# A four-layer block on one core: the first expert layer by sorted token-expert pairs instead of all experts densely

**Trace summary.** The page is one execution under the profiler, slowest core; times in us unless marked ns, Lnnn a source line. Parts: engine busy times, 40 slices in busy tenths (PEclk is TensorE's granted clock), DMA queues, the critical chain, the costliest instruction groups (busy, mean ns, idle before and its releaser), DMA issues.

```text
span 1302.6 us, 17070 instructions
## 1 busy us (share of the span) xinstructions
PE 945.6 (73%) x4876; PEld 717.8 (55%) x4876; DVE 1002.9 (77%) x2033; ACT 572.0 (44%) x670; POOL 729.5 (56%) x406
## 2 busy tenths in 40 slices
PE   2634445678989868888888586888887779995436
PEld 1223335346767753666776444677766457783326
DVE  3289998539999997699999994999999934447411
ACT  1532220366565614755655246565661342232332
POOL 3099992039998503599983031999882341111324
PEclk9655556769999977799999876899998679997569
DMA  3211110023131100231220003132213121100011
GB/s 127 66 55 59 62 51 1 0 83 93 54 96 54 42 1 3 81 97 52 93 85 12 1 0 99 49 97 64 80 40 110 37 68 38 32 16 0 23 52 53
DMA packets 49510, 69.18 MB, mean 53 GB/s; under 512 B 4893, under 2 KB 35086, under 8 KB 49328
## 3 DMA queue, kind: packets, MB, share of 16 engines
q1 hardware_dynamic: 47264, 64.44, 16.7%
q0 software_dynamic: 2192, 4.10, 0.9%
HBM read 62.07 MB, written 9.75 MB: 55 GB/s over the span
## 4 chain that ended last, share of the span: by engine, by line
PE 39%; DVE 31%; issue 13%; POOL 6%; ACT 3%; DVEq 2%; DMA 1%; ACTq 0%; POOLq 0%
PE pm L972 12%; DVE acc L1330 8%; PE pz L1003 7%; PE pw L987 7%; DVE big L1314 5%; POOL big L497 5%; DVE x L1358 2%; PE pw L799 2%; DVE act_s L1344 2%; PE pw L810 1%; PE pz L827 1%; ACT sg L744 1%; PE pm L799 1%; PE pm L946 1%; DVE chan L1131 1%
## 5 line engine op out<-in xcount | busy, mean ns | idle before, releaser
L497 POOL TENSOR_TENSOR big<-chan,b_rep 128x512 f32<-128x512 f32 x256 | 516.4, 2053 | 158.0 <-DVE chan L1144 88.7
L1314 DVE TENSOR_TENSOR_SCAN big<-big 128x1024 f32<-128x1024 f32 x128 | 332.9, 2601 | 16.5 <-POOL big L497 9.6
L1003 PE MATMUL pz<-consts_s,big 128*128 128x128 f32 x1024 | 183.2, 322 | 153.2 <-DVE big L1314 86.5
L1003 PEld LDWEIGHTS pz<-consts_s,big 128*128 128x128 f32 x1024 | 137.8, 163 | 202.8 <-DVE acc L1330 86.8
L1330 DVE SCALAR_TENSOR_TENSOR acc<-pz,c_tok,acc 128x256 f32<-128x256 f32 x512 | 213.7, 467 | 7.2 <-PE pz L1003 7.0
L744 ACT ACTIVATE sg<-pm,b_s 112x512 f32<-112x512 f32 x192 | 127.9, 687 | 196.0 <-PE pm L972 195.2
L972 PE MATMUL pm<-x_hi,w_lo 128*112 128x512 f32 x384 | 172.7, 450 | 31.9 <-DVE act_s L1344 17.9
L987 PE MATMUL pw<-w_s,act_s 112*128 112x128 f32 x1536 | 182.0, 275 | 2.0 <-DVE act_s L1344 2.0
L987 PEld LDWEIGHTS pw<-w_s,act_s 112*128 112x128 f32 x1536 | 179.2, 192 | 6.3 <-issue 2.6
L734 ACT ACTIVATE big<-chan,neg_a 128x1024 f32<-128x1024 f32 x128 | 141.6, 1143 | 93.4 <-DVE big L1314 91.7
L1344 DVE SCALAR_TENSOR_TENSOR act_s<-pm,b_s,sg 112x512 f32<-112x512 f32 x192 | 138.3, 739 | 50.6 <-ACT sg L744 50.6
(11 more groups left out here) (228 smaller groups left out, 1115.3 us busy)
## 6 DMA issues: line engine op xcount, KB each, us to landing
b_rep<-bT_scratch SPq DMA_DIRECT2D x64, 512.0 KB, 5.5
w_s<-in_w SPq DMA_DIRECT2D x33, 336.0 KB, 3.2
w_s<-in_w SPq DMA_DIRECT2D x32, 168.0 KB, 3.2
dispatch_scratch<-big POOLq DMA_DIRECT2D x1, 2064.0 KB, 9.2
big<-dispatch_scratch SPq DMA_DIRECT2D x8, 258.0 KB, 3.1
xt<-in_x SPq DMA_DIRECT2D x4, 512.0 KB, 6.1
x<-in_x SPq DMA_DIRECT2D x4, 512.0 KB, 4.9
out_y<-rows SPq DMA_DIRECT2D x4, 512.0 KB, 3.4
```

The costliest lines, as they stand in the source:

```text
L497: last = nc.gpsimd.tensor_tensor(bx[:, 2 * nn + h, b * HALF:(b + 1) * HALF], dtu[:, h, b * HALF:(b + 1) * HALF], b_rep[:, slot, b * HALF:( ...
L1003: last = nc.tensor.transpose(pz[:, q % 2, tt * DI + h * P:tt * DI + (h + 1) * P], hs[:, 2 * nn + h, (2 * q + tt) * P:(2 * q + tt + 1) * P] ...
L1314: V.tensor_tensor_scan(hs[:, m, :], dA[:, m, :], bx[:, m, :], 0.0, ALU.mult, ALU.add)\
```

**Old kernel.**

- median of 3 runs: 1301.3 us (1299.5 to 1302.23)
- profiled execution, its own time: 1305.36 us
- its span: 1302.6 us
- TensorE matmul busy: 945.6 us (73%)
- VectorE busy: 1002.9 us (77%)
- ScalarE busy: 572.0 us (44%)
- GpSimd busy: 729.5 us (56%)
- DMA, mean: 53 GB/s

**Task.**

```python
x = x + mamba(layernorm(x), ...)           # 256 channels, 16 states, scan over 1024 tokens
x = x + ffn(layernorm(x), ...)             # the layer that is changed
x = x + linear_attention(layernorm(x), ...)
x = x + moe(layernorm(x), ...)             # 8 experts, capacity 1024, top 1
...
# ffn: E = 8, I = 336, H = 128, TOP_K = 2
route = x @ router_w
w, sel = jax.lax.top_k(route, TOP_K)
w = jax.nn.softmax(w, axis=-1)
cw = jnp.zeros((T, E)).at[jnp.arange(T)[:, None], sel].add(w)
for e in range(E):
    h = x @ W1[e] + b1[e]                  # 128 -> 672
    a, g = jnp.split(h, 2, axis=-1)
    act = a * jax.nn.silu(g)
    out = out + cw[:, e:e + 1] * (act @ W2[e] + b2[e])
```

**Change tried.** In the first expert layer, each token now goes through its own two experts. In the stage between loops VectorE ranks the 2048 token-expert pairs of a batch by expert, gives every pair a row in at most 23 tiles of 128 rows (each tile belongs to one expert), and makes a list of the tiles' experts. GpSimd scatters the tokens to their rows in a scratch tensor in HBM by 16 indirect DMAs. In the loop, in groups of four tiles a turn, the tokens are loaded and transposed; SyncE reads the tile's expert from the list into a register and loads that expert's W1 and W2 into a ring of four slots. The matmuls take fp32 weights and tokens as they are, 128 tokens at a time; the biases are added by matmuls in bf16 over three parts. The outputs go to a second scratch tensor, GpSimd gathers each token's two rows by 16 indirect DMAs after its loop, and VectorE adds them with their weights. The loops over turns are written out instead of running in a hardware loop. The matmul that added b2 by token, the transposition of the expert weights and the splits of W1 and of the tokens are gone; `diff` of the attention moves from GpSimd to VectorE.

```diff
+    NTL = 2 * T // P + E - 1
+    GRP = 4
+    NG = -(-NTL // GRP)
+    RING = 4
...
+    xs_dram = nc.dram_tensor("token_scratch", (NTL * P, D), F32, kind="Internal").ap()
+    ys_dram = nc.dram_tensor("expert_scratch", (NTL * P, D), F32, kind="Internal").ap()
...
+        def group(g):
+
+            return range(g * GRP, min(g * GRP + GRP, NTL)) if g is not None and 0 <= g < NG else range(0)
...
+            def tokens(g):
+                if k is None or not group(g):
+                    return
+                if g == 0:
+                    sp.wait_ge(xs_scattered, (k + 1) * 2 * NT * 16)
+                if k * NG + g >= 2:
+                    sp.wait_ge(xgT_done, k * NG + g - 1)
+                n = len(group(g))
+                sp.dma_start(xg[:, g % 2, 0:n, :],
+                             xs_dram[g * GRP * P:(g * GRP + n) * P].rearrange("(j p) d -> p j d", p=P))\
+                    .then_inc(xg_loaded[g % 2], 16)
...
+            def weights(s):
+                if k is None or not 0 <= s < NTL:
+                    return
+                q = k * NTL + s
+                if s == 0:
+                    sp.wait_ge(emap_ready, k + 1)
+                if q >= RING:
+                    sp.wait_ge(o_done, q - RING + 1)
+                e = sp.value_load(emap[0:1, s:s + 1], min_val=0, max_val=E - 1)
+                sp.dma_start(w1_s[:, q % RING, :], w1[bass.ds(e, 1)].rearrange("o h i -> (o h) i"))\
+                    .then_inc(w_loaded[q % RING], 16)
+                sp.dma_start(w2_s[:, q % RING, :, :], w2[bass.ds(e, 1)].rearrange("o (j p) d -> p (o j) d", p=IC))\
+                    .then_inc(w_loaded[q % RING], 16)
+
+            def outputs(g):
+                if k is None or not group(g):
+                    return
+                if g == 0 and k >= 1:
+                    sp.wait_ge(gathered, k * 2 * NT * 16)
+                    sp.wait_ge(yo_stored[0], loads_of_group(k - 1, NG - 2))
+                    sp.wait_ge(yo_stored[1], loads_of_group(k - 1, NG - 1))
+                n = len(group(g))
+                sp.wait_ge(yo_ready, k * NG + g + 1)
+                sp.dma_start(ys_dram[g * GRP * P:(g * GRP + n) * P].rearrange("(j p) d -> p j d", p=P),
+                             yo[:, g % 2, 0:n, :]).then_inc(yo_stored[g % 2], 16)
+
+            def states(e, nn):
+                if i is None or e is None:
+                    return
+                slot_ = 2 * (e % 2) + nn
+
+                sp.wait_ge(bx_ready, (i * E + e) * SCANS + 2 * nn + 2)
+                sp.dma_start(b_rep[:, slot_, :],
+                             bT_dram[i:i + 1, 2 * e + nn:2 * e + nn + 1, :].rearrange("o n t -> (o n) t")
+                             .to_broadcast([P, T])).then_inc(b_loaded[slot_], 16)
+
             def turn(new, old):
-                if new is None:
-                    return
-                e, ee = new
-                if i is not None:
-                    for nn in range(2):
-                        slot = 2 * ee + nn
-
-                        sp.wait_ge(bx_ready, (i * E + e) * SCANS + 2 * nn + 2)
-                        sp.dma_start(b_rep[:, slot, :],
-                                     bT_dram[bass.ds(i, 1), bass.ds(e * 2 + nn, 1), :]
-                                     .rearrange("o n t -> (o n) t").to_broadcast([P, T]))\
-                            .then_inc(b_loaded[slot], 16)
-                if k is not None:
-
-                    sp.wait_ge(w1_split, 2 * (k * E + e) + 2)
-                    sp.dma_start(w1_s[:, :], w1[bass.ds(e + 1, 1)].rearrange("o h i -> (o h) i"))\
-                        .then_inc(w1_loaded, 16)
-
-                    sp.wait_ge(w2_done, (k * E + e) * NB + 2)
-                    sp.dma_start(w2_s[:, ee, :, :], w2[bass.ds(e, 1)]
-                                 .rearrange("o (j p) d -> p (o j) d", p=IC)).then_inc(w2_loaded[ee], 16)
+                g = E if new is None else new
+                states(new, 0)
+                if g == 0:
+                    for s in range(RING):
+                        weights(s)
+                    tokens(0)
+                states(new, 1)
+                tokens(g + 1)
+                for s in range(GRP):
+                    weights(RING + GRP * g + s)
+                    if s == 1:
+                        outputs(g - 1)
...
+        def dispatch(pool, i):
+
+            pool.wait_ge(slot_ready, i + 1)
+            pool.wait_ge(xn_ready["ffn"], i + 1)
+            if i == 0:
+                pool.wait_ge(xs_zeroed, 32)
+            else:
+                pool.wait_ge(xg_loaded[0], loads_of_group(i - 1, NG - 2))
+                pool.wait_ge(xg_loaded[1], loads_of_group(i - 1, NG - 1))
             alone(pool)
-            nc.gpsimd.tensor_tensor(one_pass(low), whole, high, ALU.subtract).then_inc(done, 1)
+            for t in range(NT):
+                for c in range(2):
+                    nc.gpsimd.indirect_dma_start(
+                        out=xs_dram, out_offset=bass.IndirectOffsetOnAxis(ap=slot[:, c, t:t + 1], axis=0),
+                        in_=xn[:, t, :], in_offset=None, bounds_check=NTL * P - 1, oob_is_err=False)\
+                        .then_inc(xs_scattered, 16)
+
+        def gather(pool, k):
+
+            pool.wait_ge(yo_stored[0], loads_of_group(k, NG - 2))
+            pool.wait_ge(yo_stored[1], loads_of_group(k, NG - 1))
+            alone(pool)
+            for t in range(NT):
+                for c in range(2):
+                    nc.gpsimd.indirect_dma_start(
+                        out=got[:, c, t, :], out_offset=None, in_=ys_dram,
+                        in_offset=bass.IndirectOffsetOnAxis(ap=slot[:, c, t:t + 1], axis=0),
+                        bounds_check=NTL * P - 1, oob_is_err=False).then_inc(gathered, 16)
...
             turns(pool, turn)
+            if k is not None:
+                gather(pool, k)
...
+            def silu(g):
+                if k is None:
+                    return
+                for s in group(g):
+                    q = k * NTL + s
+                    act.wait_ge(gu_done, q + 1)
+                    if q >= 2:
+                        act.wait_ge(act_ready, q - 1)
+                    S.activation(sg[:, q % 2, :, :], gate_of(q), ACT.Silu).then_inc(silu_ready, 1)
...
             def turn(new, old):
-                decays(old, (0, 1, 2))
-                silu(old, 0)
-                silu(old, 1)
-                silu(old, 2)
-                silu(old, 3)
-                decays(old, (3,))
-                silu(old, 4)
-                silu(old, 5)
+                if old is None:
+                    tokens(0)
+                else:
+                    decays(old, (0, 1))
+                    outputs(old - 1)
+                    decays(old, (2,))
+                    silu(old)
+                    tokens(old + 1)
+                    decays(old, (3,))
...
+            def tokens(g):
+                if k is None or not group(g):
                     return
-                e, ee = new
-                tb, jj = c // NJ, c % NJ
-                if c == 0:
-                    pe.wait_ge(w1_split, 2 * (k * E + e) + 2)
-                pe.wait_ge(act_ready, (k * E + e) * CH + c + 1)
-                for part in range(2):
-
-                    for n, (w, x_) in enumerate(((w1_lo, x1_hi), (w1_hi, x1_lo), (w1_hi, x1_hi))):
-                        last = mm(pm[0:IC, 2 * (c % 2) + part, :],
-                                  one_pass(w[:, ee, part * I + jj * IC:part * I + (jj + 1) * IC]),
-                                  one_pass(x_[:, tb * HALF:(tb + 1) * HALF]), start=(n == 0), stop=(n == 2))
-                last.then_inc(ag_ready, 1)
-
-            def down(new, tb):
-                if k is None or new is None:
+                pe.wait_ge(xg_loaded[g % 2], loads_of_group(k, g))
+                if k * NG + g >= 1:
+                    pe.wait_ge(xgT_ready, k * NG + g)
+                for j in range(len(group(g))):
+                    last = nc.tensor.transpose(pw[:, 1, j * P:(j + 1) * P], xg[:, g % 2, j, :], ident)
+                last.then_inc(xgT_done, 1)
+
+            def gate_up(g, j):
+                if k is None or j >= len(group(g)):
                     return
-                e, ee = new
-                if tb == 0:
-                    pe.wait_ge(w2_loaded[ee], (k * (E // 2) + half(e, ee) + 1) * 16)
-                pe.wait_ge(out_used, (k * E + e) * NB + tb + 1)
-                pe.wait_ge(act_ready, (k * E + e) * CH + (tb + 1) * NJ + 2)
-                for t in range(NT // NB):
+                s = g * GRP + j
+                q = k * NTL + s
+                r = q % RING
+                pe.wait_ge(w_loaded[r], (q // RING + 1) * 32)
+                if j == 0:
+                    pe.wait_ge(xgT_ready, k * NG + g + 1)
+                if s == 0:
+                    pe.wait_ge(sel_ready, k + 1)
+                if q >= 2:
+                    pe.wait_ge(act_ready, q - 1)
```

(191 more changed lines are left out.)

242 lines of the change are left out of this document (120 added, 122 removed).

**Predicted.** VectorE was taken to bound the three mixed stages, TensorE the last. Mixed stages go from 195 to 186 us, three times (27 us), the last from 127 to 103 (24 us): 51 us gained, 1251 us, range 1200 to 1305.

**Outcome.** The edit cost 2.3% of the run time.

The kernel after the change took 1331.63 us, the median of 4 runs (1328.12 to 1332.53), against 1301.76 us before (4 runs): a ratio of 1.0226, with a 95% interval of 1.0202 to 1.025. It is 2.3% slower.

The account below looks back on a forecast made before the run.

Parts of the forecast that it names:

- The gather's size: Behind each mixed stage: 16 indirect transfers at 1.14 us each, of which about 10 us show.
- what a mixed loop had to give: Mixed stage of 195 us becomes 166 us: 140 states alone, 18 new VectorE work, some 8 stalls.
- The last stage: Experts alone: tiles 60 us, gather and combine 28 us, scatter and first tile 15 us: 103 against 127.
- State rows behind weights: In each mixed stage, state rows stand behind weight loads in one queue: some 8 us of stalls.
- Tokens ahead of the first scan: Between stages, tokens must be loaded, transposed and multiplied before the first scan: 10 us.
- The scatters lay under other work between the loops: Between stages, a slot chain and 16 scatters are added, mostly under existing work.
- The rival named for a slower kernel: Clock near 0.52, TensorE over 20 us a turn, mixed stages 205 us, 1325 us total; chance of slower 0.18.

**Why the prediction was wrong.**

**The outcome and its main cause.** In what follows a mixed loop holds the state scans of one batch and the experts of another, and is taken from VectorE's first to its last scan; the norm is VectorE's first statistics of the next stage; the weighings are the 16 instructions in which VectorE adds the gathered expert rows. The forecast was 51 us faster, to 1251 us; measured were 30 us slower. The main cause of the slower kernel is the way back of the expert rows: 16 indirect gathers a batch, 1.3 us each of GpSimd's time, issued after its last scan input, while little else is left to do. VectorE waited 14.3 us for them behind the first mixed loop, and the other two look the same; behind the last expert stage 22.2 us passed from the first gather to the first weighing. With one gather in place of 16 (which leaves 15 of 16 blocks of rows out of the sum) the kernel took 1270.6 us, 61 us less than the changed kernel and 31 less than the one before: this term alone is larger than the loss. Moving the gathers ahead of GpSimd's last products did not help (1347.6 us, each loop 20 us longer), so it is their work and not only their place. A place where GpSimd is idle, under the work of the next stage, and fewer, larger gathers were not tried. The Trainium skill, in DMA: Bandwidth & Descriptors, SWDGE vs HWDGE vs iDMA, says that transfers issued from GpSimd have their descriptors computed by its own cores; the trace agrees, with GpSimd busy 1.0 us and idle 0.3 us for each gather.

**The gather's size was not the mistake.** The forecast let 10 us of it show behind a mixed loop. The stretch from last scan to norm grew by 15.9 us, of which 4.4 are the weighings: 11.5 us show. In the last stage 28 us were forecast for gather and weighings, and 26.8 us passed from the first gather to the norm. The main cause of the slower kernel was thus in the forecast, at about its size; what made the forecast wrong is the gain that was set against it.

**The step that failed: what a mixed loop had to give.** The forecast took 195 us for a mixed loop and 140 us for states alone, and put the change at 166 us, 29 saved. VectorE's timeline before the change, first and last scan of the loop with states alone and of the first mixed loop:

```profile
66.59 2.28 DVE L1314 TENSOR_TENSOR_SCAN big<-big 128x1024 f32<-128x1024 f32 x1
205.65 2.28 DVE L1314 TENSOR_TENSOR_SCAN big<-big 128x1024 f32<-128x1024 f32 x1
...
282.96 2.28 DVE L1314 TENSOR_TENSOR_SCAN big<-big 128x1024 f32<-128x1024 f32 x1
453.81 2.27 DVE L1314 TENSOR_TENSOR_SCAN big<-big 128x1024 f32<-128x1024 f32 x1
```

The window of 195 us began 21 us ahead of the first scan and ended 3 us after the last; from first to last scan a mixed loop took 170.9 us. The window of 140 us began 13.6 us ahead of the first scan and ended 12.7 us ahead of the last, so it matched the 139.1 us of that loop only by its length. The room was 31.8 us and not 55. After the change the loop takes 153.9 us and 4.4 us of weighings behind it, 158.3, which is even less than the 166 forecast; but that saves 12.6 us and not 29. The three mixed loops together saved 36 us and not 87: this is 51 of the 81 us between forecast and result. It would have been seen by taking both windows between the same two events.

**The last stage: the window again, and the tiles.** The forecast set 103 us against a window of 127 us: 60 for 23 tiles, 28 for gather and weighings, 15 for the scatters and the first tile ahead of it. From the first expert matmul to the norm the stage had taken 120.1 us and not 127. The 28 and the 15 came true (26.8 and 14.7 us); the tiles did not: from the first expert matmul to the first gather 74.6 us passed. In all the last stage gained 4 us and not 24.

The forecast had read 24 narrow expert matmuls in 2.68 us, and so 1.6 us of TensorE for a tile; its sum then took 2.6 us a tile, with no working beside it. The reading was low: the trace holds an fp32 matmul of this kind as two records. After the change 138 products of the first expert layer were issued a batch and 276 records stand there, while the bf16 ones stand once; the 384 narrow matmuls a batch that the forecast counted before the change were 192 issued. TensorE's timeline in the last expert stage after:

```profile
1120.61 0.42 PE L1093 MATMUL pm<-xgT,w_s 128*112 128x128 f32 x2
1120.87 0.22 PE L1094 MATMUL pm<-sel,bias_s 72*112 72x128 bf16 x1
1120.93 0.88 PE L1107 MATMUL pw<-w_s,act_s 112*128 112x128 f32 x6
1121.65 0.22 PE L1108 MATMUL pw<-bias_s,sel 72*128 72x128 bf16 x1
```

A pair of product and bias matmul takes 0.32 us (1120.61 to 1120.93, at a granted clock of 1.00 from 1110.9 to 1122.3 us), the second layer of a tile 0.78 us (1120.93 to 1121.71, where the next work starts): 6 x 0.32 + 0.78 = 2.7 us, and 0.14 for the transposition, 65 us for 23 tiles. The first tiles ran slower, as the same pairs at the start of the stage and the window of that stretch show:

```profile
1097.94 0.71 PE L1093 MATMUL pm<-xgT,w_s 128*112 128x128 f32 x2
1098.56 0.71 PE L1093 MATMUL pm<-xgT,w_s 128*112 128x128 f32 x2
...
1097.30:1104.20 6.90, 6.90 (x37) 6.90 (x37) 0.56 (x1) 1.70 (x2) 0.93 (x1) 0.54 0.04 14
```

A pair takes 0.61 us there, at a granted clock of 0.54, near the lower of its two levels, and TensorE had been idle for 13.7 us shortly before; that adds some 3 us. From the last matmul to the first gather another 3.5 us pass, and the rest are short waits. With 69.1 of 74 us busy TensorE sets this stage.

**State rows behind weights: right, and about as large as said.** The forecast gave 8 us a loop to it. The first rows of a turn are issued only when the ring slot of the fourth tile is free. SyncE's and GpSimd's timelines in the first mixed loop after:

```profile
291.66 0.33 SPq L423 DMA_DIRECT2D w_s<-in_w  x1
292.04 1.77 SPq L444 DMA_DIRECT2D b_rep<-bT_scratch  x2
...
299.71 14.44 POOL L597 TENSOR_TENSOR big<-chan,b_rep 128x512 f32<-128x512 f32 x8 [16.55 <-DMA b_rep<-bT_scratch]
```

With the rows issued ahead of the weights the loops lost 3 to 6 us each, and the kernel took 1304.0 us, 28 us less and level with the kernel before. So this is the second cause. With one gather and early rows together it took 1252.0 us, 80 us less, against 61 and 28 alone: nearly separate costs.

**Tokens ahead of the first scan: right for two loops of three.** Forecast were 10 us a mixed loop, measured 8.1, 7.7 and 16.6. With the first two scans moved ahead of the tiles the first scan came as early as before the change, so the tiles are what it waits for; but the loops grew by more than was won, and the kernel took 1343.9 us. Ahead of the third loop the token load goes out late. It stands in SyncE's program behind a store, issued at 813.8 us, and eight weight loads:

```profile
822.21 0.41 SPq L408 DMA_DIRECT2D xg<-token_scratch  x1
...
829.46 1.11 PE L1073 MATMUL pw<-consts_s,xg 128*128 128x128 f32 x4 [19.37 <-DMA xg<-token_scratch]
```

GpSimd's first product had begun at 820.07 us; in the first mixed loop the token load went out at 271.6 us, within 1 us of the first product. The scatters lay under other work between the loops, as said: one scatter in place of 16 brought 5 us in all, and these in the last stage, where the 15 us forecast for scatters and first tile were right in sum. There too the token load stands in SyncE's order behind the store and the weights.

**The sum of the misses.** 51 us in the mixed loops, 20 in the last stage, 5 where the gather behind the mixed loops was a little longer than said, 2 ahead of the first scans: 78 of the 81 us.

**The rival named for a slower kernel was the wrong one, though its time (1325 us) came near.** It was a granted clock near 0.52 and mixed loops of 205 us. The clock in the mixed loop was 0.81, against 0.94 before in the same stretch, and the loop became 17 us shorter. That its time came near is chance.

**What to carry to other kernels.**

Compare stages between the same two events, not between round window edges: here it overstated a mixed loop by 24 us, more than any term that the forecast added to one (18 us). When work is made sparse, add up what sorting, scattering and gathering cost on the engine that issues them and ask what that engine does at that moment: of a gather of 23 us behind the last product of the engine that paces the loop, 11.5 us showed behind each mixed loop, and behind the last stage, with nothing to cover it, all 22 us did. Where one queue in program order serves two streams, a load that waits for a free buffer holds up all that stand behind it; put the loads that pace the loop first.

**What the runs showed of the hardware.**

- A gather on GpSimd took 1.00 us alone, and 2.64 us when it began 0.4 us into a scan of 2.27 us, behind each of the three mixed loops. The Trainium skill, in SBUF — State Buffer, SBUF: two separate sides, says that VectorE and GpSimd share a pair of ports that one of them holds for a whole instruction, and that a VectorE instruction with two inputs in SBUF takes it only against a GpSimd instruction that reads SBUF; the trace agrees in that 1.6 us were added, close to the 1.8 us that the scan still ran. That the port is the reason is not shown.
- GpSimd's scan inputs took 2.03 us on average after the change and 1.83 us where the rows came early, with the same shapes; single ones took from 1.25 to 3.67 us. Why is not shown.
- After the change a scan of 1024 elements took between 2.27 and 3.29 us, 2.52 in the median.
- Fp32 matmuls with 128 columns stand as two records each in the trace (276 for 138 of the first expert layer); the transpositions (fp32 too) stand once (92 records for the 92 tiles of four batches).
- A pair of such a product and its bf16 bias matmul took 0.32 us at a granted clock of 1.00 and 0.61 us where the clock was 0.54.
